# Head scores and value products in 64x64 tiles, the values in two key halves around later scores, in the transposes' banks

### What is the reference?

```python
# L0: gated memory fusion
mem   = ctx @ W_mem.T
ctxv  = softmax(x @ mem.T / 16) @ mem
gate  = sigmoid(concat(x, ctxv) @ W_gate.T + b_gate)
x     = rmsnorm(x + gate * ctxv) * norm_w
# L1: masked cross attention and feed-forward
q     = layernorm(x) @ Wq / 8                 # 16 heads of 64
k, v  = split(ctx @ Wkv)
attn  = softmax(where(mask, q @ k.T, -inf))   # per head: the head scores
o     = attn @ v                              # per head: the value products
x     = x + tanh(attn_gate) * (o @ Wo)
x     = x + tanh(ff_gate) * (gelu(layernorm(x) @ W1) @ W2)
```

### What was edited?

The head scores are cut also by tokens: 16 products of 64 rows by 64 columns instead of 8 of 64 by 128, issued so that four neighbours lie in the four quarters of the array. The value products of a unit are cut by keys into a first half (avlo) and a second half (av), 64 by 64 each, that add up in PSUM; between the two halves stand the scores of a later unit. 14 of the 16 units do so, the last two keep the whole form with 128 rows. Their result no longer goes to CONTEXT but to the two banks of the transposes (heads_out), so a transposes stage waits until the value products before it have been read, and the other way round; CONTEXT becomes a third bank for the general stages. The five small matmuls ahead of the first two v stages (dummy) are gone, and all four lists are new.

```diff
-DUMMIES = (3, 2)
 TENSOR_ORDER = (
-    ("branch", "PE"), ("dummy", 0), ("v", "hot", 0, 0), ("dummy", 1), ("v", "hot", 0, 1), ("ctxT", 1),
...
-    ("spread", "ctx", 3, 0), ("wo", 1, 0), ("scores", "head", 2, 1),
-    ("u", 3), ("av", 1, 2), ("scores", "head", 2, 2), ("gate", 3), ("av", 1, 3), ("spread", "head", 2, 0),
-    ("wo", 1, 1), ("wo", 1, 2), ("q", 2, 3), ("wo", 1, 3), ("xhT", 3), ("spread", "head", 2, 1), ("av", 2, 0),
-    ("scores", "head", 2, 3), ("q", 3, 0), ("q", 3, 1), ("spread", "head", 2, 2), ("wo", 2, 0),
...
+    ("v", "hot", 3, 0), ("avlo", 1, 3), ("scores", "head", 2, 1), ("av", 1, 3), ("u", 3), ("v", "hot", 3, 1),
+    ("avlo", 2, 0), ("scores", "head", 2, 2), ("av", 2, 0), ("wo", 1, 3), ("gate", 3), ("q", 2, 3), ("wo", 2, 0),
+    ("spread", "head", 2, 1), ("spread", "head", 2, 2), ("xhT", 3), ("avlo", 2, 1), ("scores", "head", 2, 3),
+    ("av", 2, 1), ("q", 3, 0), ("q", 3, 1), ("avlo", 2, 2), ("scores", "head", 3, 0), ("av", 2, 2), ("h2T", 0, 0),
+    ("wo", 2, 1), ("spread", "head", 2, 3), ("wo", 2, 2), ("avlo", 2, 3), ("scores", "head", 3, 1), ("av", 2, 3),
...
-        bank = [psum(f"bank{i}", [P, BANK]) for i in range(8)]
-        GEN, PROJ, SC, SPREAD, CONTEXT = bank[0:2], bank[2], bank[3:5], bank[5:7], bank[7]
+        spread_banks = psum("spread_banks", [P, 2 * BANK])
+        bank = [psum(f"bank{i}", [P, BANK]) for i in range(6)]
+        GEN, PROJ, SC, CONTEXT = bank[0:2], bank[2], bank[3:5], bank[5]
+        SPREAD = [spread_banks[:, i * BANK:(i + 1) * BANK] for i in range(2)]
+        heads_out = spread_banks[:, :].rearrange("p (j n) -> p j n", j=2)[:, :, 0:N]
...
-                    banks = GEN + [PROJ, CONTEXT] if at < heads_begin else GEN
+                    banks = GEN + [PROJ, CONTEXT] if at < heads_begin else GEN + [CONTEXT] if nt == 1 else GEN
...
-                            for t in range(T):
-                                for i in range(2):
-                                    for half in range(2):
-                                        rows = slice(half * DH, (half + 1) * DH)
-                                        at = (t * 2 + i) * P
-                                        last = nc.tensor.matmul(
-                                            SC[half][:, at:at + P], q_sb[rows, 2 * u + i, t * P:(t + 1) * P],
-                                            k_sb[rows, 2 * u + i, b, :], start=t == 0 and i == 0,
-                                            stop=t == T - 1 and i == 1)
+                            for t, i, part, half in product(range(T), range(2), range(2), range(2)):
+                                rows = slice(half * DH, (half + 1) * DH)
+                                toks = slice(part * DH, (part + 1) * DH)
+                                at = (t * 2 + i) * P
+                                last = nc.tensor.matmul(
+                                    SC[half][toks, at:at + P],
+                                    q_sb[rows, 2 * u + i, t * P + toks.start:t * P + toks.stop],
+                                    k_sb[rows, 2 * u + i, b, :], start=t == 0 and i == 0,
+                                    stop=t == T - 1 and i == 1)
...
                     elif kind == "spread":
+                        before = path.before_in_spread_banks(st)
                         for t in range(T):
...
-                            if n >= 2:
+                            if path.nt == 1 and before and before[0] == "av":
+                                if t == 0:
+                                    te.wait_ge(dve["o"], path.at[before])
+                            elif n >= 2:
                                 te.wait_ge((act, dve)[t]["spread"], n // 2)
...
+                    elif kind in ("avlo", "av") and path.nt == 1:
...
+                        if kind == "avlo" or not quarters:
+                            before = path.before_in_spread_banks(("av", b, u))
+                            m = path.at[before] if before[0] == "spread" else path.at[("spread", "head", b, u)]
+                            te.wait_ge(act["spread"], m)
+                            te.wait_ge(dve["spread"], m)
+                            if before[0] == "av":
+                                te.wait_ge(dve["o"], path.at[before])
...
+                        if quarters:
+                            second = kind == "av"
+                            if second:
+                                te.wait_ge(pe["avlo"], path.at[("avlo", b, u)])
+                            for half in range(2):
+                                for i in range(2):
+                                    keys = slice(0, DH) if (i == 0) != second else slice(DH, P)
+                                    head = 4 * u + 2 * i + half
+                                    last = nc.tensor.matmul(
+                                        heads_out[half * DH:(half + 1) * DH, i, :],
+                                        v_sb[keys, b, head * DH:(head + 1) * DH],
+                                        probsT[keys, unit % 2, 2 * i + half, :], start=not second, stop=second)
+                        else:
+                            for h in range(4):
+                                head, half = 4 * u + h, h % 2
+                                last = nc.tensor.matmul(
+                                    heads_out[half * DH:(half + 1) * DH, h // 2, :],
+                                    v_sb[:, b, head * DH:(head + 1) * DH], probsT[:, unit % 2, h, :],
+                                    start=True, stop=True)
+                        last.then_inc(pe[kind], 1)
```

More of the change, by code:

```diff
@@ L12 @@
 from contextlib import ExitStack
+from itertools import product
 import concourse.bass as bass
@@ new lines @@
+    ("branch", "PE"), ("v", "hot", 0, 0), ("v", "hot", 0, 1), ("ctxT", 1), ("k", "hot", 0), ("ctxT", 2), ("weights",),
+    ("spread", "ctx", 0, 0), ("xT", 1), ("gatemem",), ("u", 0), ("k", "hot", 2), ("gate", 0), ("y", 1),
+    ("k", "hot", 1), ("scores", "ctx", 1, 0), ("v", "hot", 2, 0), ("k", "hot", 3), ("k", "hot", 5), ("k", "hot", 4),
+    ("xhT", 0), ("k", "hot", 6), ("k", "hot", 7), ("xT", 2), ("spread", "ctx", 1, 0), ("q", 0, 0), ("v", "hot", 1, 1),
+    ("scores", "head", 0, 0), ("q", 0, 1), ("u", 1), ("scores", "head", 0, 1), ("q", 0, 2), ("spread", "head", 0, 0),
@@ new lines @@
+    ("gate", 1), ("avlo", 0, 0), ("scores", "head", 0, 2), ("av", 0, 0), ("v", "hot", 1, 0), ("q", 0, 3),
+    ("spread", "head", 0, 1), ("wo", 0, 0), ("xhT", 1), ("avlo", 0, 1), ("scores", "head", 0, 3), ("av", 0, 1),
+    ("y", 2), ("q", 1, 0), ("scores", "ctx", 2, 0), ("spread", "head", 0, 2), ("q", 1, 2), ("avlo", 0, 2),
+    ("scores", "head", 1, 0), ("av", 0, 2), ("wo", 0, 1), ("q", 1, 1), ("ctxT", 3), ("spread", "head", 0, 3),
+    ("xT", 3), ("spread", "ctx", 2, 0), ("v", "hot", 2, 1), ("spread", "head", 1, 0), ("u", 2), ("avlo", 0, 3),
@@ new lines @@
+    ("scores", "head", 1, 1), ("av", 0, 3), ("gate", 2), ("avlo", 1, 0), ("scores", "head", 1, 2), ("av", 1, 0),
+    ("wo", 0, 2), ("wo", 0, 3), ("q", 1, 3), ("y", 3), ("spread", "head", 1, 1), ("xhT", 2), ("avlo", 1, 1),
+    ("scores", "head", 1, 3), ("av", 1, 1), ("wo", 1, 0), ("q", 2, 0), ("spread", "head", 1, 2),
+    ("scores", "ctx", 3, 0), ("spread", "head", 1, 3), ("wo", 1, 1), ("avlo", 1, 2), ("scores", "head", 2, 0),
+    ("av", 1, 2), ("q", 2, 2), ("q", 2, 1), ("spread", "ctx", 3, 0), ("wo", 1, 2), ("spread", "head", 2, 0),
@@ L73 @@
+    ("q", 3, 2), ("q", 3, 3), ("spread", "head", 3, 0), ("h2T", 0, 1), ("wo", 2, 3), ("spread", "head", 3, 1),
+    ("ff1", 0, 1), ("avlo", 3, 0), ("scores", "head", 3, 2), ("av", 3, 0), ("ff1", 0, 2), ("ff1", 0, 0),
+    ("avlo", 3, 1), ("scores", "head", 3, 3), ("av", 3, 1), ("wo", 3, 0), ("ff1", 0, 3), ("spread", "head", 3, 2),
[4 rows of a table added]
 )
 SCALAR_ORDER = (
-    ("wmem",), ("xT", 0), ("xpair",), ("y", 0), ("branch", "ACT"), ("exp", "ctx", 0, 0), ("hotpair",),
-    ("v", "hot", 0, 0), ("splitk",), ("spread", "ctx", 0, 0), ("weights",), ("u", 0), ("gatemem",), ("splitq", 0),
@@ L79 @@
[L79 to L83, removed]
@@ L94 @@
-    ("spread", "head", 2, 3), ("exp", "head", 3, 1), ("spread", "head", 3, 0), ("av", 2, 3), ("exp", "head", 3, 2),
[5 rows of a table removed]
+    ("wmem",), ("xT", 0), ("xpair",), ("y", 0), ("branch", "ACT"), ("splitv",), ("hotpair",), ("splitk",),
+    ("exp", "ctx", 0, 0), ("v", "hot", 0, 0), ("v", "hot", 0, 1), ("k", "hot", 0), ("weights",),
+    ("spread", "ctx", 0, 0), ("xT", 1), ("gatemem",), ("u", 0), ("splitq", 0), ("splitq", 1), ("k", "hot", 2),
+    ("gate", 0), ("y", 1), ("fuse", 0), ("k", "hot", 1), ("v", "hot", 2, 0), ("exp", "ctx", 1, 0), ("k", "hot", 3),
@@ new lines @@
+    ("rms", 0), ("k", "hot", 5), ("rms", 1), ("k", "hot", 4), ("k", "hot", 6), ("xhT", 0), ("mask",),
+    ("spread", "ctx", 1, 0), ("xT", 2), ("splito", 0), ("splito", 1), ("exp", "head", 0, 0), ("u", 1),
+    ("v", "hot", 1, 1), ("exp", "head", 0, 1), ("spread", "head", 0, 0), ("gate", 1), ("fuse", 1), ("rms", 2),
```

(97 more changed lines are left out.)

72 lines of the change are left out of this document (19 added, 53 removed), and 34 rows, old and new, of tables (SCALAR_ORDER, TENSOR_ORDER, VECTOR_ORDER).

### What did one profiled run look like?

One profiled execution on the slowest core, in us unless ns is written; L12 is line 12 of the kernel. 1 busy time (PEld: TensorE's weight loads), 2 busy tenths in 40 slices (PEclk: granted clock), 3 DMA queues, 4 the chain that ended last, 5 costly groups with the idle time before them and its releaser, 6 DMA issues.

```text
span 208.0 us, 4505 instructions
## 1 busy us (share of the span) xinstructions
PE 202.8 (98%) x1505; PEld 169.6 (82%) x1505; DVE 148.1 (71%) x529; ACT 130.4 (63%) x414; POOL 71.7 (34%) x74
## 2 busy tenths in 40 slices
PE   7999999999999999999999999999999999999993
PEld 3577868888689899787978988888886799988993
DVE  1789997679967698778698889997479673235310
ACT  3387657849676787674765838979996820168300
POOL 2010433853436344307250564685725006000000
PEclk9999999999999999999999999999999999999999
DMA  6995060060000000000000000015000001100011
GB/s 194 325 364 178 3 203 0 5 202 0 3 0 2 0 5 2 3 2 3 0 2 3 0 2 3 0 28 178 2 0 3 0 0 34 48 25 0 21 36 58
DMA packets 9297, 10.06 MB, mean 48 GB/s; under 512 B 1330, under 2 KB 8116, under 8 KB 9268
## 3 DMA queue, kind: packets, MB, share of 16 engines
q1 hardware_dynamic: 8468, 9.32, 13.7%
q10 hardware_dynamic: 800, 0.39, 0.6%
HBM read 8.66 MB, written 1.05 MB: 47 GB/s over the span
## 4 chain that ended last, share of the span: by engine, by line
PE 93%; DVE 3%; ACT 1%; issue 1%
PE bank L513 56%; PE bank L1342 8%; PE bank L1314 8%; PE bank L1456 8%; PE bank L1297 3%; PE bank L1352 3%; PE bank L1514 2%; PE bank L1382 2%; ACT expd L764 1%; PE bank L1235 1%; PE bank L1419 1%; PE bank L1222 1%; DVE wkv_lo L1073 1%; PE bank L1274 1%; DVE x_sb L1175 0%
## 5 line engine op out<-in xcount | busy, mean ns | idle before, releaser
L630 POOL TENSOR_TENSOR probs<-expd,row_rcp 128x512 f32<-128x512 f32 x39 | 40.3, 1052 | 54.3 <-DVE row_rcp L1008 49.8
L764 ACT ACTIVATE expd<-expd,neg_max 128x128 f32<-128x128 f32 x128 | 49.6, 392 | 2.4 <-DVE neg_max L998 2.4
L998 DVE CUSTOM_DVE_ANT_0 expd<-bank,mask_bias 128x128 f32<-128x128 f32 x128 | 28.2, 285 | 2.1 <-PE bank L1314 2.1
L513 PE MATMUL bank<-xhT_pair,wq_pair 128*128 128x256 f32 x192 | 26.1, 289 | 0.0
L513 PE MATMUL bank<-wo_pair,oT_pair 128*128 128x256 f32 x192 | 26.0, 287 | 0.0
L513 PEld LDWEIGHTS bank<-xhT_pair,wq_pair 128*128 128x128 f32 x192 | 23.8, 191 | 2.0 <-issue 1.2
L764 ACT ACTIVATION_READ_ACCUMULATOR expd<-expd,neg_max 128x1 f32 x128 | 24.4, 191 | 0.0
L513 PEld LDWEIGHTS bank<-wo_pair,oT_pair 128*128 128x128 f32 x192 | 23.9, 190 | 0.5 <-issue 0.4
L513 PE MATMUL bank<-wq_pair,gelu_pair 128*128 128x256 f32 x192 | 23.6, 283 | 0.1
L513 PEld LDWEIGHTS bank<-wq_pair,gelu_pair 128*128 128x128 f32 x192 | 23.3, 192 | 0.5 <-DVE x_sb L1175 0.4
L1342 PE MATMUL bank<-ident,probs 128*128 128x128 f32 x160 | 21.1, 275 | 0.0
(11 more groups left out here) (163 smaller groups left out, 360.3 us busy)
## 6 DMA issues: line engine op xcount, KB each, us to landing
stage<-in_L_xattn_W_dram SPq DMA_DIRECT2D x2, 1024.0 KB, 5.2
x_sb<-in_x_dram SPq DMA_DIRECT2D x4, 256.0 KB, 6.5
wkv_sb<-in_L_xattn_Wkv_dram SPq DMA_DIRECT2D x2, 512.0 KB, 5.9
stage<-in_L_xattn_Wq_dram SPq DMA_DIRECT2D x1, 1024.0 KB, 9.6
stage<-in_L_xattn_Wo_dram SPq DMA_DIRECT2D x1, 1024.0 KB, 5.6
out_dram<-x_sb SPq DMA_DIRECT2D x8, 128.0 KB, 1.9
ctx_sb<-in_ctx_dram SPq DMA_DIRECT2D x4, 192.0 KB, 6.2
probs<-in_L_xattn_W_gate_dram SPq DMA_DIRECT2D x1, 512.0 KB, 8.6
```

Source lines behind the costliest of these rows:

```text
L513: last = nc.tensor.matmul(bank_ap, lhs(a), rhs(c), start=start and n == 0, stop=stop and n == 2)
L630: nc.gpsimd.tensor_tensor(probs[:, r, :].rearrange("p (h k) -> p h k", h=hb), expd[:, r, :].rearrange("p (h k) -> p h k", h=hb), row_rcp[: ...
L764: last = nc.scalar.activation(here, here, ACT.Exp, bias=neg_max[:, r, h:h + 1], scale=-1.0, accum_out=row_sum[:, r, h:h + 1])
L998: last = nc.vector.tensor_tensor_reduce(expd[:, r, h * w:(h + 1) * w], SC[n % 2][:, h * w:(h + 1) * w], mask_bias[:, first:first + w], -1. ...
```

### How long did it take before?

| | |
|---|---|
| time, median of 3 | 209.7 us (209.37 to 210.01) |
| span of the profiled execution | 208.0 us |
| TensorE matmuls busy | 202.8 us, 98% of the span |
| TensorE weight loads busy | 169.6 us, 82% |
| VectorE busy | 148.1 us, 71% |
| ScalarE busy | 130.4 us, 63% |
| GpSimd busy | 71.7 us, 34% |
| granted TensorE clock, mean | 0.998 |

### Faster or slower?

New time over old: 1.051, so slower.

The changed kernel takes 220.69 us (median, 219.83 to 221.42) against 209.85 us: 1.051 times the time before, 95% interval 1.047 to 1.055. It is 10.8 us slower, where 2.8 us less was forecast.

The account below looks back on a forecast made before the run. The prediction took TensorE to bound the kernel in the heads. Shape changes -2.9, removed dummies -0.2 and tight places in shared banks +0.3 summed to -2.8 us, so 206.9 us, range 203.8 to 210.4.

Parts of the forecast that it names:

- TensorE bounds the kernel in the heads.: In the heads: TensorE's matmuls are busy 98% of the span, and the chain of waits runs through them almost without break.
- New lists move stalls both ways: no net.: All four new stage lists: stalls were expected to move both ways, with no net effect on the time.
- 0.3 us on places that are tight: Shared banks: transposes wait for both reads of the value products before them, mostly with 2 us for that; 0.3 us added.
- 18 changes of tile shape fewer, 2.9 us.: TensorE in the heads: 36 changes of tile shape instead of 54, at 0.16 us each, saving 2.9 us.
- The dummies: Five small matmuls removed ahead of the first v stages: about 0.5 us in all, counted as a saving of 0.2 us.
- some short waits: General stages: a third general bank may save some short waits; no size was given.
- the slower case: Scores' 32 weight loads keep today's spacing: 1.94 us instead of 1.09, 13.6 us more, about 220 us; slower overall had chance 0.18.

### Why was the prediction wrong?

**The main cause.** In the new order of stages, which goes with the shared banks, TensorE waits for VectorE and ScalarE, where it worked back to back before. From one matmul's start to the next there is a usual interval for each form. The intervals with over 0.4 us more than that lose 12.4 us in the changed kernel and 1.3 us before, while the work itself is the same, 181.7 and 182.0 us. The tiles aren't the cause: with the old tiles in the changed kernel it took 220.78 us instead of 220.69. Of the 12.4 us, 9.1 lie in eight intervals in the heads, and only one of those, 1.7 us, ends with VectorE's read of value products out of the banks that they share with the transposes. The others are lateness of the order itself, for the most part late copies of the transposed probabilities. Neither half of the trade is good alone: the new order with the old tiles, the value products in a bank of their own and gelu put late took 224.95 us (there with two general banks instead of three), the old order (with a few stages moved, which the sharing demands) in shared banks 243.8 us with whole and 253.6 us with halved value products, all against 209.7 to 210.0 us. The numbers don't add up to the 10.8 us, since the order was made for those banks; how the loss divides between the two can't be told, and isn't claimed.

**"TensorE bounds the kernel in the heads."** True before, at 98% busy, with that order of the stages. I carried it over to the changed kernel and priced the change in TensorE's time alone. There the chain runs through TensorE for 60% of the span.

**"New lists move stalls both ways: no net."** This is the step that failed: the term was put at nothing without a reason, and the long intervals grew by 11.1 us. An order in which TensorE loses only 1.3 us in long intervals can hardly be beaten, but easily spoilt. Part of it could have been read off the lists: ScalarE has the gelu stage ff1 0,1 between the exp of two units, hence two more table loads of 1.28 us, in front of copies for which TensorE waits. Putting that stage behind the exp (and for it one feed-forward stage later on TensorE) brought the kernel from 220.7 to 216.8 us. The two loads, 2.6 us, had made TensorE wait 2.08 us, and behind that wait 12 matmuls took 1.7 us longer in a stretch at half clock; both are gone, and a new wait of 1.18 us has come. By the Trainium skill, "ScalarE activation tables: per-element evaluation and per-set limits", section "What a function is on this engine", two functions of different sets are one table load of 1283 ns apart; this trace agrees, with 1.28 us.

**"0.3 us on places that are tight" in the shared banks.** A mis-sized term, by far. One such wait alone took 1.56 us in the changed kernel, and with gelu put late a second came with 1.18 us; under the old order eight of them took 16.5 us. I had compared two reads of some 0.6 us each with about 2 us of TensorE's work in between, as if the reads began when the value products ended. But VectorE works through a list: its read of the first value products began about 3.1 us after they had ended, behind a gate and an rms stage. Before, it began 3.5 us after them, and nothing waited.

**"18 changes of tile shape fewer, 2.9 us."** The mechanism was right, and so was the size, nearly. The trace has 54 changes of shape before and 36 in the changed kernel. Each delays the next start of TensorE by 0.09 to 0.13 us and the one after by another 0.05 to 0.10 us. That comes to 9.8 us before and 6.5 us in the changed kernel, 0.18 us each, so some 3.3 us were saved on TensorE. By the Trainium skill, "TensorEngine Tiling (Array Packing)", section "Key Properties", a change of tiling mode drains the engine; the trace agrees in that each change costs time, 0.18 us. In the time it isn't seen: with the tiles alone undone the kernel took 220.78 us instead of 220.69. My reading, argued and not measured, is that an engine that waits for others can't pass on what it saves.

**The dummies and the third bank.** Without the five small matmuls ahead of the first v stages, which were to give 0.2 us, the first head scores start at 36.70 us instead of 37.39 us, so the start isn't slower; of that 0.7 us no part was isolated. The third general bank, which was to save "some short waits", seems to be what the new order lives on: with two general banks, the old tiles and no shared banks that order took 237.0 us, with waits of 4.1 and 5.1 us for a bank that gelu had yet to read, and 224.95 us with gelu late. But this bank wasn't tested by itself.

**The way to the other side.** I priced the slower case at about 220 us, which is what came, but by another way: by weight loads of the small tiles at the spacing of the old ones, 1.94 us for the 32 of a scores stage. The trace has them in 0.89 us. That the number fits is luck and proves nothing for its mechanism.

### What carries over to other kernels?

When a change moves results into a buffer that others use, look up in each engine's list how late that buffer is read today: that lag, and not the length of the read, is what the next writer will wait. Where an engine is 98% busy by a tuned order, a new order is a risk of its own and needs a price, and a saving on that engine needn't reach the time once it waits for others. Mending single stalls doesn't tell much: of four mended spots one gave 3.9 us, and the other three together nothing.

### What did the runs show of the hardware?

- Float32 matmuls on 64x64 tiles in the four quarters of the array start 27 ns apart on average (32 with 128 columns in 0.87 us), and their 32 weight loads take 0.89 us. Between full-array stages, a scores stage of 16 instructions on 64x128 tiles took 1.09 us up to the start of the next stage, and one of 32 on 64x64 tiles 1.10 us. So cutting finer gained nothing by itself.
- A change of tile shape, between 128x128, 64x128, 128x64 and 64x64, delays the next start by 0.09 to 0.13 us and the one after by 0.05 to 0.10 us more: 9.8 us for 54 changes in the kernel before, 6.5 us for 36 in the changed one.
- A wait of TensorE can cost more than its length: behind one of 2.08 us, from 1.3 us after its end, the granted clock was 0.5 (1.2 GHz) for 3.4 us, and 12 matmuls took 1.7 us longer. The length of the wait doesn't decide it by itself. With the tiles alone undone such a stretch followed a wait of 1.84 us, but waits of 1.56 and 1.46 us in the changed kernel, of 1.90 us with four spots of the lists mended, and of 3.10 us in the old order in shared banks (at 150 us) were followed by none.
- Under the old order in shared banks, with halved value products and waits of 2 to 3 us at many places, the mean granted clock was 0.945.
